# Second attention: scores and value products on plain float32 operands instead of split ones

## The chip, the cores and the metric

The program runs on one core of one Trainium2 chip. The metric is the device time of one execution in microseconds (us). TensorE is called PE below, its weight loads PEld; VectorE is DVE, ScalarE is ACT, GpSimd is POOL, SyncE is SP. TensorE's clock has two levels, 1.2 and 2.4 GHz; the profile gives the granted clock as a share of the higher one.

## The reference

64 sequences of 32 tokens with 512 features pass through two attention blocks and two linear layers with low-rank experts. The change concerns the second attention, which in the reference is, with 32 heads of 16 features:

```
q, k, v = (proj(w_q), proj(w_k), proj(w_v))
scores = jnp.einsum('bhqd,bhkd->bhqk', q, k) / jnp.sqrt(jnp.float32(D_K))
attn = jax.nn.softmax(scores, axis=-1)
out = jnp.einsum('bhqk,bhkd->bhqd', attn, v)
```

All of it is float32.

## The kernel before

The 2048 tokens are cut into 4 chunks of 512. Almost every matmul is made of three: an operand x is split into `x_hi`, its rounding to the shorter float32r format, and `x_lo = x - x_hi`, also in float32r, and the kernel adds hi·hi, hi·lo and lo·hi in PSUM (`three`, lines 433 to 437). ACT makes the `_hi` parts with a Copy (`copy`, line 728), POOL makes most `_lo` parts with a subtraction (`lo`, line 1407), and DVE makes the `_lo` parts of what it reads from PSUM. Weights arrive as pieces in three `raw` buffers and are split in the same way by ACT and POOL (`split_upto`), one piece after another; a piece's place in each engine's program is fixed by the calls of `refill`.

Each engine's instruction order is written out by hand; the engines meet at semaphores. Four PSUM banks form a ring that every projection passes through (`ring_order`, `opened`, `taken`); four more banks, `att`, hold attention scores.

The first attention takes the span's first 1344 us (32 steps). The second attention and the two linear layers take the rest, in 16 units: unit u handles one chunk c and one block hb of 8 heads, which lie as four row groups of 32 partitions (`quarter(r)`), each holding an even and an odd head (`q` = 0, 1). PE's order in a unit (`unit`, line 638) is: scores of the even heads (`scores2(u, 0)`), value products of the unit before (`values2(u - 1)`), scores of the odd heads (`scores2(u, 1)`), a turn of the values by four transposes on plain float32 data (`turn`, line 472), the projections sk, sq, sv of the next unit (36 matmuls of 128x512), and then, depending on hb, up to 84 more such matmuls of the output projection and the linear layers of an earlier chunk.

Scores and value products are small: K = 32 rows, 128 columns. Four of them, one for each row group, stand behind one another and run side by side in the four quarters of PE's rows; a timeline row shows them as one line "x4". A call of `scores2` has 4 tiles x 3 parts x 4 row groups = 48 matmuls (line 572), a call of `values2` has 4 x 2 x 3 x 4 = 96 (line 584). There are 32 calls of the first and 16 of the second.

Around them: ACT copies the scores out of `att` (`scores_out2`, four copies, tile sT), DVE turns them and does the softmax (`softmax_first2`, `softmax_second2`, tiles sc and pT), ACT does the exponential. Then the operands are split: ACT makes p_hi and POOL p_lo of the turned probabilities pT (`probs_hi`, `probs_lo2`), ACT makes k_hi and two q_hi (the queries times a 0/1 column, one for the even and one for the odd heads) from PSUM and DVE the lo parts (`keys_lo`, `queries_lo`), ACT makes v_hi and DVE v_lo of the turned values. `values2(u)` waits for both p_lo, the next `scores2` for the q_lo and k_lo.

Of the kernel before, what the change touches and what calls it, by code (L numbers as in the profile page):

```python
# [219 lines left out]
def build(nc, xT, pos, idx, idx_tile, mask, bias, consts, stream, outT, yT):  # L220
    with ExitStack() as ctx:
# [6 lines left out]
        def sems(names):  # L228
            return (sem(n) for n in names.split())
# [32 lines left out]
        with ExitStack() as second:  # L262
            k2_hi, k2_lo = (sb(n, [P, CT], F32R, second) for n in ("k2_hi", "k2_lo"))
            v2_hi, v2_lo = ([sb(f"{n}{q}", [P, TILES, P], F32R, second) for q in range(2)] for n in ("v2_hi", "v2_lo"))
            q2_hi, q2_lo = (sb(n, [P, 2, CT], F32R, second) for n in ("q2_hi", "q2_lo"))
# [3 lines left out]
            p2_hi, p2_lo = (sb(n, [P, 2, TILES * GROUP, T], F32R, second) for n in ("p2_hi", "p2_lo"))  # L269
# [31 lines left out]
        zeroed, q2_hi_ok, k2_hi_ok, v2_hi_ok, o2_act, o2_dve, o2_hi_ok, o2_ok, p2_ok = sems(  # L301
            "zeroed q2_hi_ok k2_hi_ok v2_hi_ok o2_act o2_dve o2_hi_ok o2_ok p2_ok")
# [127 lines left out]
        def _(pe):  # L430
# [130 lines left out]
            def scores2(u, q):  # L561

                for which in ("sq", "sk"):
                    taken((which, u))
                if u or q:
                    pe.wait_ge(s2_evac, u * 8 + q * 4)
                else:
                    pe.wait_ge(o_ok, STEPS * 4)
                for t in range(TILES):
                    for i, (k, x) in enumerate(((k2_hi, q2_hi), (k2_lo, q2_hi), (k2_hi, q2_lo))):  # L570
                        for r in range(GROUP):
                            ins = nc.tensor.matmul(att[:, r, tile(t)], k[quarter(r), tile(t)], x[quarter(r), q, tile(t)],  # L572
                                                   start=i == 0, stop=i == 2)
                ins.then_inc(s2_full, 1)

            def values2(u):
                out = [opened((f"pv{b}", u)) for b in range(BANKS)]
                pe.wait_ge(p2_ok, u * 2 + 2)
                taken(("svT", u))
                for t in range(TILES):  # L580
                    for q in range(2):
                        for i, (v, p) in enumerate(((v2_hi, p2_hi), (v2_lo, p2_hi), (v2_hi, p2_lo))):
                            for b in range(4):
                                ins = nc.tensor.matmul(out[b][:, tile(t)], v[q][quarter(b), t, :],  # L584
                                                       p[quarter(b), q, t * GROUP:(t + 1) * GROUP, :],
                                                       start=q == 0 and i == 0, stop=q == 1 and i == 2)
                                if (t, q, i) == (TILES - 1, 1, 2):
                                    full((f"pv{b}", u), ins)
# [135 lines left out]
        def _(act):  # L724
# [139 lines left out]
            def queries_out(u):  # L864
                out = full(("sq", u))
                for q in range(2):
                    copy(q2_hi[:, q, :], out[:, :], cst[:, C_EVEN + q:C_EVEN + q + 1]).then_inc(q2_hi_ok, 1)

            def keys_out(u):
                copy(k2_hi[:, :], full(("sk", u))[:, :]).then_inc(k2_hi_ok, 1)  # L870

# [13 lines left out]
            def turned_values(u):  # L885
                out = full(("svT", u))
                if u == 0:
                    act.wait_ge(zeroed, 4)
                for q in range(2):
                    copy(of_parity(v2_hi[q], q), turned_of_parity(out, q)).then_inc(v2_hi_ok, 1)  # L890
# [37 lines left out]
            def unit(u):  # L928
# [19 lines left out]
                probs_hi(soft2(u, 0), half(p2_hi, 0), half(pT2, 0))  # L948
                if u < UNITS - 1:
                    keys_out(u + 1)  # L950
                exponent(soft2(u, 1), half(sc2, 1), HD2 ** -0.5)
                if u < UNITS - 1:
                    queries_out(u + 1)
                    values_f("sv", u + 1)
                    refill("sq", u + 1)
                probs_hi(soft2(u, 1), half(p2_hi, 1), half(pT2, 1))
                if u < UNITS - 1:
                    refill("sv", u + 1)
# [40 lines left out]
            act.wait_ge(qk_ok, STEPS * 5)  # L999
            keys_out(0)  # L1000
            queries_out(0)
# [30 lines left out]
        def _(dve):  # L1032
# [171 lines left out]
            def queries_lo(u):  # L1204
                name = "sq", u
                dve.wait_ge(q2_hi_ok, u * 2 + 2)
                for q in range(2):
                    ins = stt(out=q2_lo[:, q, :], in0=ring[USE[name][0]][:, :], scalar=cst[:, C_EVEN + q:C_EVEN + q + 1],
                              in1=f(q2_hi[:, q, :]), op0=ALU.mult, op1=ALU.subtract)
                free(name, ins)  # L1210

            def keys_lo(u):
                name = "sk", u
                dve.wait_ge(k2_hi_ok, u + 1)
                free(name, tt(k2_lo[:, :], ring[USE[name][0]][:, :], f(k2_hi[:, :]), ALU.subtract))
# [18 lines left out]


            def values_lo2(u):
                name = "svT", u
                dve.wait_ge(v2_hi_ok, u * 2 + 2)
                for q in range(2):
                    ins = tt(of_parity(v2_lo[q], q), turned_of_parity(ring[USE[name][0]], q), f(of_parity(v2_hi[q], q)),  # L1240
                             ALU.subtract)
                free(name, ins)
# [74 lines left out]
            def unit(u, chain):  # L1317
# [17 lines left out]
                if u < UNITS - 1:  # L1335
                    keys_lo(u + 1)
                    queries_lo(u + 1)
                softmax_second2(u, 1)
                values_lo2(u)
# [34 lines left out]
            keys_lo(0)  # L1374
            queries_lo(0)
# [27 lines left out]
        def _(pool):  # L1403
# [72 lines left out]
            def probs_lo2(u, h):  # L1476
                pool.wait_ge(p_hi_ok, soft2(u, h) + 1)
                lo(half(p2_lo, h), half(pT2, h), half(p2_hi, h)).then_inc(p2_ok, 1)

            def unit(u):  # L1480
# [12 lines left out]
                probs_lo2(u, 0)  # L1493
                if u < UNITS - 1:
                    refill("sq", u + 1)
                probs_lo2(u, 1)
                if u < UNITS - 1:
                    refill("sv", u + 1)
# [24 lines left out]
            for x in (*v2_hi, *v2_lo):  # L1523
                nc.gpsimd.memset(f(x[:, :, :]), 0.0).then_inc(zeroed, 1)
# [110 lines left out]
```

## Time and profile before

| | us |
|---|---|
| median of 3 runs | 1921.55 (1920.84 to 1922.42) |
| the profiled execution's own time | 1917.7 |
| its span from first to last instruction | 1915.9 |
| PE busy, matmuls | 1805.2 (94%) |
| DVE busy | 1262.1 (66%) |
| POOL busy | 1056.2 (55%) |
| ACT busy | 852.8 (45%) |
| mean granted clock of PE | 0.957 |

Busy time of PE counts a matmul from its start to its modelled end, and these overlap: how long a stretch of matmuls takes is read from the starts. The chain of work that ended last is 77% PE. The difference between the profiled execution's time and its span, 1.8 us, lies before the first and behind the last instruction.

### The profile page before, as it was taken

What the parts mean: (1) busy time and instruction counts of PE and PEld (TensorE: products, weight loads), DVE (VectorE), ACT (ScalarE), POOL (GpSimd) and SP (SyncE); (2) the same over time, 40 slices, a digit from 0 to 9 for tenths busy, and PEclk for the clock granted to TensorE, in tenths of its full rate; (3) what the DMA queues carried; (4) which work ended last, traced back from release to release, by engine and by line L of the source; (5) the groups of instructions that cost most, each with busy time, mean ns of one, the idle gap of its engine ahead of it and who ended that gap; (6) DMA issues with size and microseconds to landing.
All of it is one profiled execution on the core that took longest, in us unless ns stands there. A gap on an engine that the chain in (4) does not pass through costs nothing.

```text
span 1915.9 us, 29807 instructions
## 1 busy us (share of the span) xinstructions
PE 1805.2 (94%) x11680; PEld 1489.1 (78%) x11680; DVE 1262.1 (66%) x1886; ACT 852.8 (45%) x1480; POOL 1056.2 (55%) x760
## 2 busy tenths in 40 slices
PE   6689999999999999999999999999878989899887
PEld 5568888878888887888888788887767778788776
DVE  4897767677767767767767767776455755564632
ACT  4335443434444343444444344434456656465521
POOL 6456565656565566566566566655444546436340
PEclk9899999999999999999999999999877989989989
DMA  5222332332333233233232333322322122223211
GB/s 174 61 71 87 93 94 83 89 101 85 91 98 90 74 92 103 87 100 93 82 90 83 99 103 89 87 86 78 94 66 66 55 84 66 94 66 90 97 42 44
DMA packets 77754, 164.11 MB, mean 86 GB/s; under 512 B 8880, under 2 KB 9136, under 8 KB 76720
## 3 DMA queue, kind: packets, MB, share of 16 engines
q1 hardware_dynamic: 77616, 162.21, 28.5%
q8 instruction: 94, 1.54, 0.3%
q14 instruction: 44, 0.36, 0.1%
HBM read 153.78 MB, written 8.39 MB: 85 GB/s over the span
## 4 chain that ended last, share of the span: by engine, by line
PE 77%; DVE 10%; POOL 4%; ACT 3%; issue 3%; DMA 2%; POOLq 0%; SPq 0%; DVEq 0%; ACTq 0%
PE ring L435 22%; PE ring L436 22%; PE ring L437 22%; PE att L507 2%; POOL w_lo L1407 2%; PE ring L584 2%; PE att L572 2%; PE att L435 2%; PE ring L472 2%; PE att L437 2%; PE att L436 1%; DMA raw<-in_stream 1%; ACT sT L728 1%; POOL act_lo L1407 1%; DVE sc L1155 1%
## 5 line engine op out<-in xcount | busy, mean ns | idle before, releaser
L1407 POOL TENSOR_TENSOR w_lo<-raw,w_hi 128x512 fp32r<-128x512 f32 (+1 forms) x472 | 696.4, 1489 | 364.0 <-ACT w_hi L728 363.7
L435 PE MATMUL ring<-act_hi,w_hi 128*128 128x512 f32 x1200 | 483.6, 403 | 25.6 <-POOL w_lo L1407 15.5
L436 PE MATMUL ring<-act_hi,w_lo 128*128 128x512 f32 x1200 | 476.4, 397 | 0.0
L437 PE MATMUL ring<-act_lo,w_hi 128*128 128x512 f32 x1200 | 474.8, 396 | 0.0
L728 ACT ACTIVATE w_hi<-raw 128x512 fp32r<-128x512 f32 (+1 forms) x472 | 308.4, 677 | 103.7 <-DMA raw<-in_stream 63.4
L1407 POOL TENSOR_TENSOR q_lo<-roping,q_hi 128x512 fp32r<-128x512 f32 x128 | 165.9, 1296 | 243.1 <-ACT q_hi L728 243.1
L435 PEld LDWEIGHTS ring<-act_hi,w_hi 128*128 128x128 f32 x1200 | 231.7, 193 | 78.4 <-issue 16.3
L435 PE MATMUL ring<-o_hi,w_hi 128*128 128x512 f32 x704 | 277.8, 395 | 11.0 <-DVE o_lo L1109 8.7
L436 PE MATMUL ring<-o_hi,w_lo 128*128 128x512 f32 x704 | 275.6, 391 | 0.0
L437 PE MATMUL ring<-o_lo,w_hi 128*128 128x512 f32 x704 | 275.5, 391 | 0.0
L728 ACT ACTIVATE q_hi<-roping 128x512 fp32r<-128x512 f32 x128 | 80.9, 632 | 425.3 <-DVE roping L1104 425.3
L437 PEld LDWEIGHTS ring<-act_lo,w_hi 128*128 128x128 f32 x1200 | 230.3, 192 | 50.0
L436 PEld LDWEIGHTS ring<-act_hi,w_lo 128*128 128x128 f32 x1200 | 231.1, 193 | 48.4
L1099 DVE TENSOR_TENSOR roping<-ring,cos_t 128x512 f32<-128x512 f32 x160 | 109.9, 687 | 163.3 <-PE ring L437 155.1
L728 ACT ACTIVATE sT<-att 32x512 f32<-32x512 f32 x256 | 150.5, 588 | 105.4 <-PE att L437 99.7
L1104 DVE TENSOR_TENSOR roping<-roping 128x512 f32<-128x512 f32 x160 | 174.3, 1089 | 17.4 <-DVE roping L1101 0.9
L435 PEld LDWEIGHTS ring<-o_hi,w_hi 128*128 128x128 f32 x704 | 132.6, 188 | 39.5 <-issue 9.1
L437 PEld LDWEIGHTS ring<-o_lo,w_hi 128*128 128x128 f32 x704 | 132.6, 188 | 28.0
L436 PEld LDWEIGHTS ring<-o_hi,w_lo 128*128 128x128 f32 x704 | 132.7, 188 | 27.7
L1100 DVE TENSOR_TENSOR roping<-ring,sin_t 64x512 f32<-64x512 f32 x160 | 110.9, 693 | 5.0
L1101 DVE TENSOR_TENSOR roping<-ring,sin_t 64x512 f32<-64x512 f32 x160 | 109.5, 684 | 4.9
L435 PE MATMUL ring<-h_hi,w_hi 128*128 128x512 f32 x240 | 98.3, 410 | 9.6 <-POOL h_lo L1407 7.5
(125 smaller groups left out, 2638.4 us busy)
## 6 DMA issues: line engine op xcount, KB each, us to landing
raw<-in_stream SPq DMA_DIRECT2D x232, 320.0 KB, 2.9
raw<-in_stream SPq DMA_DIRECT2D x240, 256.0 KB, 2.7
raw<-in_xT SPq DMA_DIRECT2D x16, 256.0 KB, 2.7
y_T<-y_acc SPq DMA_DIRECT2D x4, 1024.0 KB, 4.9
raw<-y_T SPq DMA_DIRECT2D x16, 256.0 KB, 3.1
x<-in_xT SPq DMA_DIRECT2D x16, 256.0 KB, 3.8
out_T<-x SPq DMA_DIRECT2D x3, 1024.0 KB, 6.3
out_T<-x SPq DMA_DIRECT2D x4, 256.0 KB, 2.1
```

The lines of the kernel that those rows point to most:

```text
L435: nc.tensor.matmul(out, w[0], x[0], start=start, stop=False)
L436: nc.tensor.matmul(out, w[1], x[0], start=False, stop=False)
L437: return nc.tensor.matmul(out, w[0], x[1], start=False, stop=stop)
L472: ins = nc.tensor.transpose(out[:, tile(t)], src(t), ident)
L507: ins = nc.tensor.matmul(att[:, b, tile(t)], v[quarter(b), t, :], p[quarter(b), heads, :], start=i == 0, stop=i == 2)
L572: ins = nc.tensor.matmul(att[:, r, tile(t)], k[quarter(r), tile(t)], x[quarter(r), q, tile(t)], start=i == 0, stop=i == 2)
L728: return nc.scalar.activation(out, in_, ACT.Copy, scale=scale)
L1099: tt(r_cos[:, half, :], out[:, :], cos_t[:, c, :], ALU.mult).then_inc(rope_part, 1)
L1100: tt(r_sin[0:64, half, :], out[64:128, :], sin_t[0:64, c, :], ALU.mult).then_inc(rope_part, 1)
L1101: free(name, tt(r_sin[64:128, half, :], out[0:64, :], sin_t[64:128, c, :], ALU.mult))
L1104: tt(r_cos[:, half, :], r_cos[:, half, :], r_sin[:, half, :], ALU.add).then_inc(rope_sum, 1)
L1407: return nc.gpsimd.tensor_tensor(out, whole, f(hi), ALU.subtract)
```

## The change

Queries, keys, values and probabilities of the second attention are no longer split. `k2_f`, `q2_f`, `v2_t` and `pT2` are plain float32 tiles, and each product is one matmul on them where three on float32r parts stood. DVE now makes the keys (a copy from PSUM) and the two queries (a multiplication by the 0/1 column) that ACT and DVE made together; ACT alone copies the turned values; the splits of the probabilities on ACT and POOL go. `values2` waits for pT itself. The core of the diff:

```diff
-                    for i, (k, x) in enumerate(((k2_hi, q2_hi), (k2_lo, q2_hi), (k2_hi, q2_lo))):
-                        for r in range(GROUP):
-                            ins = nc.tensor.matmul(att[:, r, tile(t)], k[quarter(r), tile(t)], x[quarter(r), q, tile(t)],
-                                                   start=i == 0, stop=i == 2)
+                    for r in range(GROUP):
+                        ins = nc.tensor.matmul(att[:, r, tile(t)], k2_f[quarter(r), tile(t)],
+                                               q2_f[quarter(r), q, tile(t)], start=True, stop=True)
...
-                pe.wait_ge(p2_ok, u * 2 + 2)
+                pe.wait_ge(pT_ok, soft2(u, 1) + 1)
...
-                        for i, (v, p) in enumerate(((v2_hi, p2_hi), (v2_lo, p2_hi), (v2_hi, p2_lo))):
-                            for b in range(4):
-                                ins = nc.tensor.matmul(out[b][:, tile(t)], v[q][quarter(b), t, :],
...
+                        for b in range(4):
+                            ins = nc.tensor.matmul(out[b][:, tile(t)], v2_t[q][quarter(b), t, :],
+                                                   pT2[quarter(b), q, t * GROUP:(t + 1) * GROUP, :],
+                                                   start=q == 0, stop=q == 1)
...
-                probs_hi(soft2(u, 0), half(p2_hi, 0), half(pT2, 0))
-                if u < UNITS - 1:
-                    keys_out(u + 1)
                 exponent(soft2(u, 1), half(sc2, 1), HD2 ** -0.5)
                 if u < UNITS - 1:
-                    queries_out(u + 1)
+                    refill("sq", u + 1)
                     values_f("sv", u + 1)
-                    refill("sq", u + 1)
-                probs_hi(soft2(u, 1), half(p2_hi, 1), half(pT2, 1))
-                if u < UNITS - 1:
                     refill("sv", u + 1)
...
-            def queries_lo(u):
+            def queries_out(u):
                 name = "sq", u
-                dve.wait_ge(q2_hi_ok, u * 2 + 2)
+                out = full(name)
                 for q in range(2):
-                    ins = stt(out=q2_lo[:, q, :], in0=ring[USE[name][0]][:, :], scalar=cst[:, C_EVEN + q:C_EVEN + q + 1],
-                              in1=f(q2_hi[:, q, :]), op0=ALU.mult, op1=ALU.subtract)
+                    ins = ts(q2_f[:, q, :], out[:, :], cst[:, C_EVEN + q:C_EVEN + q + 1], None, ALU.mult)
                 free(name, ins)
...
-                free(name, tt(k2_lo[:, :], ring[USE[name][0]][:, :], f(k2_hi[:, :]), ALU.subtract))
+                free(name, nc.vector.tensor_copy(k2_f[:, :], full(name)[:, :]))
...
-                probs_lo2(u, 0)
                 if u < UNITS - 1:
                     refill("sq", u + 1)
-                probs_lo2(u, 1)
-                if u < UNITS - 1:
                     refill("sv", u + 1)
```

PE, the end of a call of `values2` and the beginning of the `scores2` behind it, in the kernel before (names without buffer numbers; x4 are the four row groups of one part):

```order
L584 MATMUL ring<-p_hi,v_hi 128x128 x4
L584 MATMUL ring<-p_hi,v_lo 128x128 x4
L584 MATMUL ring<-p_lo,v_hi 128x128 x4
L572 MATMUL att<-q_hi,k_hi 128x128 x4
L572 MATMUL att<-q_hi,k_lo 128x128 x4
L572 MATMUL att<-q_lo,k_hi 128x128 x4
```

The same place and one unit's calls in the changed kernel:

```order
L569 MATMUL att<-q_f,k_f 128x128 x16
L580 MATMUL ring<-pT,v_t 128x128 x32
L569 MATMUL att<-q_f,k_f 128x128 x16
L470 MATMUL ring<-cst,v_f 128x128 x4
L433 MATMUL ring<-act_hi,w_hi 128x512
```

Of three rows x4 one is left: 16 matmuls in a call of `scores2` and 32 in one of `values2`, still four row groups in turn.

POOL, one unit of the kernel before, up to the first instruction of the next (line 1407 is `lo`):

```order
L1407 TENSOR_TENSOR o_lo<-o_f,o_hi 128x512
L1407 TENSOR_TENSOR p_lo<-pT,p_hi 128x512
L1407 TENSOR_TENSOR w_lo<-raw,w_hi 128x512 x2
L1407 TENSOR_TENSOR p_lo<-pT,p_hi 128x512
L1407 TENSOR_TENSOR act_lo<-raw,act_hi 128x512 x4
L1407 TENSOR_TENSOR w_lo<-raw,w_hi 128x512
L1407 TENSOR_TENSOR o_lo<-o_f,o_hi 128x512
```

and the same in the changed kernel:

```order
L1375 TENSOR_TENSOR o_lo<-o_f,o_hi 128x512
L1375 TENSOR_TENSOR w_lo<-raw,w_hi 128x512 x2
L1375 TENSOR_TENSOR act_lo<-raw,act_hi 128x512 x4
L1375 TENSOR_TENSOR w_lo<-raw,w_hi 128x512
L1375 TENSOR_TENSOR o_lo<-o_f,o_hi 128x512
```

The splits of weights and activations no longer stand behind a p_lo that waits for the softmax.

## Rows read from the trace of the kernel before

**Rows 1.** The page: span, and busy time of each engine.
```profile
span 1915.9 us, 29807 instructions
PE 1805.2 (94%) x11680; PEld 1489.1 (78%) x11680; DVE 1262.1 (66%) x1886; ACT 852.8 (45%) x1480; POOL 1056.2 (55%) x760
```

**Rows 2.** Windows: units and tail; engines' busy us (x instructions), clock, DMA share, GB/s.
```profile
1344.00:1816.00 472.00, 425.22 (x4279) 363.27 (x4280) 266.71 (x475) 266.07 (x472) 228.22 (x165) 0.88 0.26 79
1816.00:1916.00 100.00, 80.49 (x399) 63.70 (x397) 34.09 (x93) 21.23 (x38) 28.15 (x20) 0.88 0.12 41
```

**Rows 3.** Waits of PE in 1344 to 1816: us in total, times, longest.
```profile
PE att L572 <- ACT sT L728: 18.8, 9, 4.3
PE ring L584 <- POOL p_lo L1407: 15.3, 4, 3.8
PE ring L584 <- DVE act_lo L1310: 5.2, 1, 5.2
```

**Rows 4.** Timeline, clock 1.00: start, us from first start to last end, instructions.
```profile
1569.66 0.60 PE L472 MATMUL ring<-cst,lg 128*128 128x128 f32 x4
...
1570.35 0.28 PE L572 MATMUL att<-q_hi,k_lo 32*128 32x128 f32 x4
1570.40 0.20 PEld L572 LDWEIGHTS att<-q_lo,k_hi 32*128 32x128 f32 x4
1570.46 0.28 PE L572 MATMUL att<-q_lo,k_hi 32*128 32x128 f32 x4
1570.51 0.20 PEld L572 LDWEIGHTS att<-q_hi,k_hi 32*128 32x128 f32 x4
...
1574.15 0.28 PE L584 MATMUL ring<-p_lo,v_hi 32*128 32x128 f32 x4
```

**Rows 5.** The instructions of line 472: duration in ns, least, median, most.
```profile
L472 PE MATMUL ring<-cst,lg x32: 270/272/477, 1508.1 to 1893.3; 128*128 128x128 f32 x32
```

**Rows 6.** Timeline, clock 0.50, in a call of values2.
```profile
1381.93 0.45 PE L584 MATMUL ring<-p_lo,v_hi 32*128 32x128 f32 x4
1382.04 0.37 PEld L584 LDWEIGHTS ring<-p_hi,v_hi 32*128 32x128 f32 x4
1382.14 0.45 PE L584 MATMUL ring<-p_hi,v_hi 32*128 32x128 f32 x4
```

**Rows 7.** Windows over single stretches of PE; columns as in rows 2.
```profile
1376.00:1379.50 3.50, 1.58 (x49) 1.42 (x48) 2.93 (x7) 2.71 (x6) 2.25 (x2) 1.00 0.00 0
1381.20:1386.60 5.40, 5.13 (x96) 5.16 (x100) 0.00 (x0) 0.67 (x2) 1.25 (x2) 0.50 0.49 146
1389.90:1393.20 3.30, 3.30 (x10) 2.68 (x9) 2.47 (x6) 2.39 (x4) 0.00 (x0) 0.50 0.00 0
1486.40:1492.50 6.10, 5.79 (x194) 5.45 (x192) 1.98 (x3) 4.68 (x8) 6.10 (x6) 1.00 0.42 132
1731.50:1737.90 6.40, 5.27 (x174) 4.92 (x176) 1.90 (x3) 4.78 (x9) 6.40 (x6) 1.00 0.35 96
1738.00:1741.30 3.30, 3.30 (x35) 3.08 (x31) 2.50 (x5) 1.16 (x3) 0.99 (x1) 0.53 0.52 169
```

**Rows 8.** Groups of instructions: busy us, mean ns of one, idle before; removed ones, and a copy.
```profile
L728 ACT ACTIVATE p_hi<-pT 128x512 fp32r<-128x512 f32 x30 | 19.0, 633 | 17.5 <-DVE pT L1156 17.5
L728 ACT ACTIVATE q_hi<-ring,cst 128x512 fp32r<-128x512 f32 x30 | 18.8, 679 | 5.0 <-PE ring L437 5.0
L1407 POOL TENSOR_TENSOR p_lo<-pT,p_hi 128x512 fp32r<-128x512 f32 x30 | 44.9, 1498 | 1.1 <-ACT p_hi L728 1.0
L1208 DVE SCALAR_TENSOR_TENSOR q_lo<-ring,cst,q_hi 128x512 fp32r<-128x512 f32 x32 | 22.6, 747 | 25.6 <-ACT q_hi L728 25.6
L1118 DVE COPY y_acc<-ring 128x512 f32<-128x512 f32 x20 | 13.2, 676 | 0.0
```

**Rows 9.** Timeline: the softmax's end in unit 1 and the value products behind it.
```profile
1377.68 0.71 DVE L1156 STREAM_TRANSPOSE pT<-sc 128x512 f32<-128x512 f32 x1
...
1381.47 0.48 PE L584 MATMUL ring<-p_hi,v_hi 32*128 32x128 f32 x4 [3.81 <-POOL p_lo L1407]
```

More of the change, by code:

```diff
@@ L262, in build @@
         with ExitStack() as second:
-            k2_hi, k2_lo = (sb(n, [P, CT], F32R, second) for n in ("k2_hi", "k2_lo"))
-            v2_hi, v2_lo = ([sb(f"{n}{q}", [P, TILES, P], F32R, second) for q in range(2)] for n in ("v2_hi", "v2_lo"))
-            q2_hi, q2_lo = (sb(n, [P, 2, CT], F32R, second) for n in ("q2_hi", "q2_lo"))
+            k2_f = sb("k2_f", [P, CT], of=second)
+            v2_t = [sb(f"v2_t{q}", [P, TILES, P], of=second) for q in range(2)]
+            q2_f = sb("q2_f", [P, 2, CT], of=second)
             sT2 = sb("sT2", [P, TILES * GROUP, T], of=second)
@@ L268, in build @@
             sc2, pT2 = (sb(n, [P, 2, TILES * GROUP, T], of=second) for n in ("sc2", "pT2"))
-            p2_hi, p2_lo = (sb(n, [P, 2, TILES * GROUP, T], F32R, second) for n in ("p2_hi", "p2_lo"))
             act_hi.append(sb("act_hi2", [P, KC, CT], F32R, second))
@@ L300, in build @@
         s2_full, s2_evac, sT2_free = sems("s2_full s2_evac sT2_free")
-        zeroed, q2_hi_ok, k2_hi_ok, v2_hi_ok, o2_act, o2_dve, o2_hi_ok, o2_ok, p2_ok = sems(
-            "zeroed q2_hi_ok k2_hi_ok v2_hi_ok o2_act o2_dve o2_hi_ok o2_ok p2_ok")
+        zeroed, o2_act, o2_dve, o2_hi_ok, o2_ok = sems("zeroed o2_act o2_dve o2_hi_ok o2_ok")
         a1_hi_ok, a1_ok, a2_hi_ok, routing, d_ok, route_exp, gating, gate_ok, h2_hi_ok, h2_ok = sems(
@@ L581, in values2 @@
                     for q in range(2):
-                        for i, (v, p) in enumerate(((v2_hi, p2_hi), (v2_lo, p2_hi), (v2_hi, p2_lo))):
-                            for b in range(4):
-                                ins = nc.tensor.matmul(out[b][:, tile(t)], v[q][quarter(b), t, :],
[L585 to L588, printed above, removed]
+                        for b in range(4):
+                            ins = nc.tensor.matmul(out[b][:, tile(t)], v2_t[q][quarter(b), t, :],
+                                                   pT2[quarter(b), q, t * GROUP:(t + 1) * GROUP, :],
+                                                   start=q == 0, stop=q == 1)
+                            if (t, q) == (TILES - 1, 1):
+                                full((f"pv{b}", u), ins)
             def out2(j, c):
@@ L860, in step_end @@
                     refill("y3", s - 1)
[L864 to L870, printed above, removed]
             def attention_out2(u):
@@ L887, in turned_values @@
                 if u == 0:
-                    act.wait_ge(zeroed, 4)
+                    act.wait_ge(zeroed, 2)
                 for q in range(2):
-                    copy(of_parity(v2_hi[q], q), turned_of_parity(out, q)).then_inc(v2_hi_ok, 1)
+                    ins = copy(of_parity(v2_t[q], q), turned_of_parity(out, q))
+                ins.then_inc(ring_free[USE["svT", u][0]], 1)
             def residual_hi(j, c):
@@ L998, in _ @@
                     refill("b3", c - 1)
-            act.wait_ge(qk_ok, STEPS * 5)
-            keys_out(0)
-            queries_out(0)
             attention_out(STEPS - 1)
@@ L1200, in step, with keys_out @@
                     add_b(c - 1)
-            def queries_lo(u):
+            def queries_out(u):
                 name = "sq", u
-                dve.wait_ge(q2_hi_ok, u * 2 + 2)
+                out = full(name)
                 for q in range(2):
-                    ins = stt(out=q2_lo[:, q, :], in0=ring[USE[name][0]][:, :], scalar=cst[:, C_EVEN + q:C_EVEN + q + 1],
-                              in1=f(q2_hi[:, q, :]), op0=ALU.mult, op1=ALU.subtract)
+                    ins = ts(q2_f[:, q, :], out[:, :], cst[:, C_EVEN + q:C_EVEN + q + 1], None, ALU.mult)
                 free(name, ins)
-            def keys_lo(u):
+            def keys_out(u):
                 name = "sk", u
-                dve.wait_ge(k2_hi_ok, u + 1)
-                free(name, tt(k2_lo[:, :], ring[USE[name][0]][:, :], f(k2_hi[:, :]), ALU.subtract))
+                free(name, nc.vector.tensor_copy(k2_f[:, :], full(name)[:, :]))
             def attention_out2(u):
@@ L1233, in softmax_second2 @@
                 softmax_second(soft2(u, h), half(sc2, h), half(pT2, h))
[L1236 to L1242, printed above, removed]
             def add_residual(j, c):
@@ L1335, in unit @@
                 if u < UNITS - 1:
-                    keys_lo(u + 1)
-                    queries_lo(u + 1)
+                    keys_out(u + 1)
+                    queries_out(u + 1)
                 softmax_second2(u, 1)
-                values_lo2(u)
                 if c and hb == 0:
@@ L1373, in _ @@
             dve.wait_ge(qk_ok, STEPS * 5)
-            keys_lo(0)
-            queries_lo(0)
+            keys_out(0)
+            queries_out(0)
             attention_lo(STEPS - 1)
@@ L1474, in attention_lo2 @@
                 lo(o_lo[:, u % KC, :], o2_f[:, :], o_hi[:, u % KC, :]).then_inc(o2_ok, 1)
-            def probs_lo2(u, h):
-                pool.wait_ge(p_hi_ok, soft2(u, h) + 1)
-                lo(half(p2_lo, h), half(pT2, h), half(p2_hi, h)).then_inc(p2_ok, 1)
             def unit(u):
@@ L1522, in _ @@
                 step(s)
-            for x in (*v2_hi, *v2_lo):
-                nc.gpsimd.memset(f(x[:, :, :]), 0.0).then_inc(zeroed, 1)
+            for x in v2_t:
+                nc.gpsimd.memset(x[:, :, :], 0.0).then_inc(zeroed, 1)
             for which in ("sk", "sq", "sv"):
```

## The prediction

> **What bounds the kernel now.** I read the page first: PE is busy for 94% of the span, no other engine for more than 66% [rows 1], so the end is set by PE's own work and by what it waits for. Then the windows: the change touches the units from 1344 us on. There PE ran at a mean clock of 0.88 [rows 2], and it waited: 18.8 us for ACT's copies of the scores, 15.3 us for p_lo, 5.2 us for an act_lo [rows 3]. Then the timeline of the small products. At full clock the row of four that starts at 1570.35 and the one at 1574.15 are 34 rows apart, so four products side by side take 3.80 / 34 = 0.112 us, and loads and products take turns: load at 1570.40, product at 1570.46, load at 1570.51 [rows 4]. A quarter of PE's rows thus spends half of the 0.112 us on a load, 0.056, and half on its 128 columns. At half clock it is twice that: 1381.93, load at 1382.04, 1382.14 [rows 6]. Last, windows over single stretches show where the clock falls, below.
>
> A plain unit has 0.112 x 3 x 16 = 5.4 us of these products; all 256 groups of four products (32 calls of 4, 16 calls of 8) take 256 x 0.335 = 85.8 us at full clock.
>
> **The products.** 3072 matmuls become 1024, and the trace has no plain float32 product, so its price is bounded. Below: each runs like a split one, 0.112 us for four. Above: a plain product must multiply both parts of both operands, so two loads and, for each, both parts of the 128 columns; with nothing side by side that is four times two such parts. The nearest row for plain float32 data is the turn of line 472: four in 0.60 us, 0.272 us for one, so (0.60 - 0.272) / 3 = 0.109 us for 128 columns, twice the 0.056 of a split product [rows 4, 5]. A part with its load is then 0.056 + 0.109 = 0.165 us; all eight in a row are 1.32 us for four products.
>
> Between 0.112 and 1.32 I take 0.66 us, an estimate. The three rows that were one product stood four instructions apart, so that loads and products of all quarters ran together [rows 4]. Now both parts of a product belong to one instruction and follow each other on one quarter; the second load has to wait for the first part's columns, as it does in the rows. Products start in the order of the program there, so the next quarter can begin only beside the second part of the one before. That is one product per 0.165 us, 0.66 for four, 256 x 0.66 = 169.0 us: **+83 us at full clock**.
>
> The Trainium skill has two rules here. "FP8 and Floating Point Precision", section "TensorE Precision Notes", counts four passes for true float32: by that count, 4 x 0.112 = 0.45 us, the sum would be +28 us; that way is a rival below. "TensorE: Matmul & The Clock Gate", "Part 3: Packing small matmuls", lets a weight load overlap matmuls only where the row group differs, and matmuls start strictly in order: by that rule the parts of one product cannot overlap, and 0.66 stands. No row here shows it for plain operands.
>
> **The waits.** p_hi (0.63 us) and p_lo (1.50 us with its share of POOL's queue) [rows 8] go from the end of the softmax: pT was there at 1377.68 + 0.71 = 1378.39, the value products began at 1381.47 after a wait of 3.81 [rows 9]. Without the split they could begin 3.1 us earlier, and PE arrives 1.3 us later, since the scores ahead take 4 x 0.325 longer. The four waits go: **-15 us**. Each of the nine waits for ACT's copies stands between two calls of scores with the value products in between, which now take 8 x 0.325 = 2.6 us longer; the longest, 4.3, leaves 1.7: **-17 us**. The act_lo wait hangs on a `raw` buffer that POOL freed late, behind p_lo; it goes: **-5 us**. The other waits stay.
>
> **The other engines.** DVE's key copy costs about the 0.676 of a copy from PSUM and its query products 0.75 each at most, as the q_lo they replace [rows 8]; v_lo goes. They wait for PE's sk and sq now instead of ACT's q_hi, and the second softmax half queues behind them; it is ready 3.1 us earlier all the same, so this costs nothing while PE's stretch is longer than before. If that cover were gone, it would be 2.2 us a unit, under 35 in all. ACT's k_hi, q_hi and p_hi, some 3.2 us a unit, lay beside PE: nothing. `values_f` moves behind the refill of sq, one to three pieces; its reader, a turn, comes a whole unit's scores later: nothing. SP's DMAs are the same.
>
> **The clock.** Of 472 us at a mean of 0.88, 0.12 x 472 = 57 us of full-clock time are lost. PE has no matmul in 472 - 425 = 47 us of it; I count half of those as at half clock, which costs nothing there, 0.5 x 24 = 12; 45 is what the half clock now costs the units [rows 2]. Most falls come with a wait beside small products: in 1376 to 1379.5 the clock was full, in the value products after the wait it was half, and it came back only 3.3 us into the dense projections [rows 7]. Where small products stood for 6 us without a wait, 1486.4 to 1492.5, it held; with waits of 1.1 us, 1731.5 to 1737.9, it was half right after [rows 7]. If the clock held in the new kernel, these 45 us would come back nearly whole, and the sum would be 83 - 37 - 45 = +1 us.
>
> I take it that it does not hold. The new stretch of scores, values, scores is 16 x 0.66 = 10.6 us instead of 5.4, and in it each quarter streams columns for 0.218 of 0.66 us, before for 0.056 of 0.112: the array does less per us than in any stretch that held. In the rows the fall came between 3.5 and 5.2 us after small products began (1376 to 1379.5 still full, 1381.2 on half) or after 6.4 us (1731.5 to 1737.9) [rows 7]; I take 4.2, within the first. Then 6.4 us of each stretch run at half, +6.4; the turn, +0.4; 3.3 us of projections behind it at half, +1.65 [rows 7]. That is 8.45 us in each of 16 stretches: **+135 us**. The sum is 83 - 37 - 45 + 135 = +136 us. The profiled execution took 1917.7, 3.85 less than the median of the runs; the change is laid on the median: 1921.6 + 136 = 2057, rounded to **2055 us**. Its own range is 2025 to 2085: the fall after 6.4 us instead of 4.2 is 16 x 2.2 = 35 less, after 3.5 us 11 more, and half of the 37 of waits kept is 19 more.
>
> **Rivals.**
> 1. The clock holds: +1 us, about 1922. For it: the two halves of neighbouring products stream beside each other, PE has no wait in the stretch, and without waits the clock held. Against it: the thin use of the array. It decides if the stretch shows 1.00 throughout.
> 2. Faster: the quarters do run side by side, both parts of each overlapping other quarters, 2 x 0.165 = 0.33 us for four as now. Then PE's work is unchanged and shorter chains remain: -15 - 5 of waits, half of the 45 of clock, -43 at best, -20 at least: 1880 to 1902, say 1899. The point is whether four products start within 0.01 us, as they do now. Against it: both parts are one instruction.
> 3. Four passes at 0.45 us for four, the skill's count above: +28 us of products, -15 - 9 of waits, and of the clock's 45 nothing to all comes back: 1900 to 1926, say 1917.
> 4. Nothing side by side, 1.32 us for four: +252 us, less the waits, 2130 and more. For it: no row shows plain products in neighbouring quarters at once.
> 5. The clock falls in some stretches only, between 1930 and 2025.
>
> That the change does not do what it says is excluded by its instruction order, where the p_lo are gone.
>
> **The numbers.** Forecast 0.55, rival 1 0.14, rivals 2 and 3 0.16 together, rival 4 0.08, rival 5 0.07. Likeliest: 2055. The range has to take in the forecast, rivals 5 and 1 and the upper part of 2 and 3 to leave out no more than 2 in 10: 1900 to 2085. What a measurement here can tell from no change is about 0.2%, 3.8 us. Faster by more: 0.13 from rivals 2 and 3 and 0.05 from rival 1, 0.18. Within: 0.05 and 0.03, 0.08. Slower: 0.74.
>
> **What would show it.** Steps to check: four plain products at full clock 0.66 us from start to start; a values call of 5.3 us at full clock and 10.6 at half; no PE wait for p_lo and hardly one for sT; the clock half in the later part of every unit's stretch and a mean of some 0.75 in the units; DVE's new copies at 0.7 us. Wrong, if four products take 0.33 or 0.45 us, if they start one by one without overlap (1.3 us), or if the clock stays full through 10 us of them.

## The result, and the profile after

| | us |
|---|---|
| median before (4 runs) | 1921.99 (1920.84 to 1923.27) |
| median after (4 runs) | **1856.42** (1855.24 to 1857.78) |
| ratio, 95% interval | **0.966** (0.9645 to 0.9676) |

The kernel is 65.6 us faster. The forecast was 2055 us, and the range began at 1900: the prediction was wrong, its sign included. The page of the kernel after:

```profile
span 1854.4 us, 27612 instructions
PE 1745.0 (94%) x10656; PEld 1429.6 (77%) x10656; DVE 1258.9 (68%) x1854; ACT 808.3 (44%) x1400; POOL 1011.0 (55%) x726
```

Against [rows 1] the span is 61.5 us shorter, and PE is busy for 60.2 us less. POOL has lost its p_lo, ACT its p_hi, and neither was the bound. PE has only 1024 records fewer: 3072 split products had one record each, and of the 1024 plain ones each has two (the timeline below shows x32 for 16 products).

Windows from 1344 us, where the second attention begins, to the end of the span, first of the kernel before, then of the one after (us, then busy time and instructions of PE, PEld, DVE, ACT, POOL, then granted clock):

```profile
1344.00:1915.90 571.90, 505.71 (x4676) 426.97 (x4676) 300.80 (x567) 287.30 (x509) 256.37 (x185) 0.88 0.24 72
```
```profile
1344.00:1854.40 510.40, 443.48 (x3657) 365.80 (x3655) 299.88 (x538) 244.21 (x434) 210.91 (x153) 0.95 0.27 81
```

This pair is the key to all that follows. 571.9 - 505.7 = 66.2 us without a matmul before, 510.4 - 443.5 = 66.9 after: **in sum the waits gave nothing.** All 62 us came out of PE's busy time, and the clock stands at 0.95 where it was 0.88.

The same amount of waiting lies in other places. Those waits of PE after that the text below uses, from 1344 on (us in total, times, longest):

```profile
PE att L569 <- ACT sT L724: 31.6, 12, 6.3
PE ring L433 <- POOL h_lo L1375: 7.9, 3, 2.8
PE ring L580 <- DVE pT L1136: 6.1, 4, 2.0
PE ring L470 <- DVE o_f L1201: 2.8, 4, 1.0
PE att L569 <- DVE q_f L1188: 2.0, 2, 1.0
PE ring L580 <- DVE act_lo L1279: 1.7, 1, 1.7
```

The 15.3 us for p_lo of [rows 3] are gone, and a wait for pT of 6.1 has come in their place. The wait for act_lo fell from 5.2 to 1.7. But the wait for sT, which was to shrink from 18.8, grew to 31.6.

Now the products. Timeline of unit 7's first part at full clock, then of unit 2's behind a wait (start, us from the first start to the last end):

```profile
1513.20 1.17 PE L569 MATMUL att<-q_f,k_f 32*128 32x128 f32 x32
1515.01 2.07 PE L580 MATMUL ring<-pT,v_t 32*128 32x128 f32 x64 [0.64 <-issue]
1518.01 1.17 PE L569 MATMUL att<-q_f,k_f 32*128 32x128 f32 x32 [0.93 <-ACT sT L724]
...
1395.71 3.16 PE L580 MATMUL ring<-pT,v_t 32*128 32x128 f32 x64 [2.04 <-DVE pT L1136]
1398.56 1.74 PE L569 MATMUL att<-q_f,k_f 32*128 32x128 f32 x32
```

A call of scores, four sets of four plain products, takes 1.17 us, the end of the last one (0.27) included: (1.17 - 0.27) / 4 = 0.225 us a set, where the prediction had 0.66, and the split ones 0.335. A call of values is (2.07 - 0.27) / 8 = 0.225 as well. Behind the wait that ended at 1395.71 the value products ran at full clock at first, and then at half; windows over the same place:

```profile
1395.70:1396.30 0.60, 0.59 (x20) 0.60 (x24) 0.00 (x0) 0.47 (x1) 0.14 (x1) 1.00 0.84 253
1396.30:1399.60 3.30, 3.30 (x75) 3.30 (x72) 0.44 (x1) 0.48 (x1) 0.00 (x0) 0.53 0.42 133
1399.70:1401.00 1.30, 0.88 (x21) 0.72 (x16) 1.24 (x3) 0.59 (x2) 0.00 (x0) 0.93 0.02 6
```

Worked out from these mean clocks, the fall lies at about 1396.5 and the return at about 1399.9, an estimate: the clock came back within the second call of scores, among the plain products. In the kernel before, the fall of unit 1 lasted through the split value products and scores, and ended only 3.3 us into the dense projections [rows 7].

### The profile page after: what moved, and what is told of

Read it like the earlier page. It is cut to its first block, busy times and chain, and to the rows that moved or that the text cites. A ratio compares the mean times of both kernels' runs of the same rounds, so it can differ in the third digit from the quotient of the medians.

```text
span 1854.4 us, 27612 instructions
## 1 busy us (share of the span) xinstructions
PE 1745.0 (94%) x10656; PEld 1429.6 (77%) x10656; DVE 1258.9 (68%) x1854; ACT 808.3 (44%) x1400; POOL 1011.0 (55%) x726
## 4 chain that ended last, share of the span: by engine, by line
PE 77%; DVE 11%; ACT 3%; POOL 3%; issue 3%; DMA 2%; POOLq 0%; DVEq 0%; SPq 0%; ACTq 0%
PE ring L433 23%; PE ring L434 22%; PE ring L435 22%; PE att L505 2%; POOL w_lo L1375 2%; PE att L433 2%; PE att L435 2%; PE att L434 2%; ACT sT L724 1%; PE ring L470 1%; DMA raw<-in_stream 1%; DVE sc L1135 1%; PE att L569 1%; DVE sc L1118 1%; PE ring L580 1%
## 5 line engine op out<-in xcount | busy, mean ns | idle before, releaser
L433 PE MATMUL ring<-act_hi,w_hi 128*128 128x512 f32 x1200 | 478.8, 399 | 25.7 <-POOL w_lo L1375 17.1
L433 PEld LDWEIGHTS ring<-act_hi,w_hi 128*128 128x128 f32 x1200 | 228.3, 190 | 78.1 <-issue 17.3
L810 ACT ACTIVATE sc<-sc 128x512 f32<-128x512 f32 x64 | 40.5, 633 | 152.6 <-DVE sc L1118 152.6
```

What stands on the lines that cost most here:

```text
L433: nc.tensor.matmul(out, w[0], x[0], start=start, stop=False)
L810: nc.scalar.activation(s, s, ACT.Exp, scale=scale).then_inc(exp_ok, 1)
```

## The experiments

### What one small product costs, and what it does to the clock

Two programs with nothing but products, four row groups in turn unless said, each stretch behind 24 dense matmuls. Their core, with w weight and m moving columns, and x plain or split data (on one group, r runs over 1, 1, 1, 1; on two over 1, 2, 1, 2):

```python
for n, r in enumerate(range(GROUP)):
    mm(att[0:w, r, 0:m], x[quarter(r), 0, (i + n) % 4 * P:(i + n) % 4 * P + w],
       x[quarter(r), 1 + i % 2, (i % 4) * P:(i % 4) * P + m], start=True, stop=True)
```

> Computes nothing of the reference: x is copied to the output, and PE runs stretches of small products alone, each on a line of its own and behind 24 dense matmuls of 128x512, then four stretches behind a rest of some 6 us. K = 32 rows, four row groups in turn unless said. Theory L (the loads bound both kinds; a split product has one load of 128 columns, a plain one two, four groups load side by side in 0.11 us, the columns lie beside the loads): four split products 0.112 us, four plain 0.224 us at full clock; with only 64 moving columns still 0.112 and 0.224; with only 64 weight columns 0.056 to 0.07 and 0.112 to 0.14. Theory T (my prediction's: on one row group a load and its columns take turns, half of the time each): with 64 moving columns and with 64 weight columns the same, some 0.084 split and 0.168 plain. On a single row group, by L, four split products take 0.43 if only loads count, and 0.64 if load and columns exclude each other there; plain twice that. With 512 columns: if a plain product streams its columns twice, 0.43 for four; four times, 0.85; split 0.21. Clock, behind a rest: if plain products bring the clock up by themselves, their 96 sets take 22 to 26 us with a mean clock over 0.9, and 192 sets of split products stay at half clock (some 40 us, clock 0.5); if any products bring it up after some time, both show over 0.85.

Windows, each over one stretch. In this order: plain on four groups; plain on one group, its first part; plain on two groups; split on four; split on one; split with 64 moving columns; split with 64 weight columns; plain with 64 moving; plain with 64 weight columns; plain with 512 moving; split with 512 (the last two 24 sets, all others 48, the first part of one group 30 records). Columns: us, PE, PEld, ACT, POOL, clock:

```profile
42.14:53.07 10.93, 10.93 (x385) 10.81 (x385) 0.00 (x0) 0.00 (x0) 1.00 0.02 4
58.73:62.00 3.27, 3.27 (x30) 3.27 (x30) 0.00 (x0) 0.00 (x0) 1.00 0.00 0
144.79:166.42 21.63, 21.63 (x385) 21.51 (x384) 0.00 (x0) 0.00 (x0) 1.00 0.01 2
172.09:177.60 5.51, 5.51 (x194) 5.44 (x193) 0.00 (x0) 0.00 (x0) 1.00 0.01 3
183.27:221.85 38.58, 38.58 (x193) 38.46 (x192) 0.00 (x0) 0.00 (x0) 0.54 0.00 1
229.93:236.75 6.82, 6.82 (x194) 6.75 (x193) 0.00 (x0) 0.00 (x0) 0.79 0.02 5
244.24:247.27 3.03, 3.03 (x193) 2.96 (x192) 0.00 (x0) 0.00 (x0) 1.00 0.02 5
252.94:263.82 10.88, 10.88 (x386) 10.81 (x385) 0.00 (x0) 0.00 (x0) 1.00 0.02 5
269.48:280.12 10.64, 10.64 (x386) 10.47 (x385) 0.00 (x0) 0.00 (x0) 1.00 0.01 3
285.80:306.61 20.81, 20.81 (x193) 9.74 (x192) 0.00 (x0) 0.00 (x0) 1.00 0.00 1
312.29:317.98 5.69, 5.69 (x98) 4.67 (x97) 0.00 (x0) 0.00 (x0) 1.00 0.01 3
```

At full clock, the last one's end counted in, four products take:

| | split | plain |
|---|---|---|
| four groups, 128 weight and 128 moving columns | 5.51 / 48 = 0.115 | 10.93 / 48 = 0.228 |
| two groups | | 21.63 / 48 = 0.451 |
| one group | 38.58 x 0.54 / 48 = 0.434 | 3.27 / 30 x 8 = 0.872 |
| 64 moving columns | 6.82 x 0.79 / 48 = 0.112 | 0.227 |
| 64 weight columns | 0.063 | 0.222 |
| 512 moving columns | 0.237 | 20.81 / 24 = 0.867 |

Half the moving columns change nothing, so the turns of theory T (0.084 and 0.168) are out. Half the weight columns halve the split product: its weight load is its price, and its columns lie beside loads, on one row group as well (0.434 / 4 = 0.109 a product there, and not 0.16). A plain product did not follow theory L in one point: with 64 weight columns it still takes 0.222. By its time it streams its columns four times (0.867 for 512, where the split product has 0.237), and for 128 columns four passes take as long as two loads. The second program tests that:

> Computes nothing of the reference: x is copied to the output, and PE runs five stretches of 48 sets of four small products on four row groups, K = 32, each behind 24 dense matmuls. If a plain product takes the longer of two loads of its weight columns (0.107 for 128, 0.053 for 64) and four passes of its moving columns (0.053 for 128, 0.027 for 64, 0.107 for 256), sets of four take at full clock: weights 64 and moving 64: 0.112 us (5.4 us the stretch); weights 128, moving 256: 0.43 (20.6); weights 64, moving 256: 0.43; weights 128, moving 32: 0.224 (10.8); split with weights 64 and moving 64: 0.056 to 0.063 (2.7 to 3.0). If a fixed time of 0.22 a set bounded the plain products instead, the first stretch would take 10.7 too.

Windows: weights 64 and moving 64; 128 and 256; 64 and 256; 128 and 32; split with 64 and 64:

```profile
41.30:50.23 8.93, 6.21 (x386) 5.87 (x385) 0.00 (x0) 0.00 (x0) 1.00 0.02 4
55.90:76.83 20.93, 20.93 (x386) 19.58 (x385) 0.00 (x0) 0.00 (x0) 1.00 0.01 2
82.51:103.39 20.88, 20.88 (x386) 14.49 (x385) 0.00 (x0) 0.00 (x0) 1.00 0.01 2
109.07:126.33 17.26, 17.26 (x385) 17.20 (x385) 0.00 (x0) 0.00 (x0) 0.61 0.01 3
133.65:136.60 2.95, 2.95 (x193) 2.88 (x192) 0.00 (x0) 0.00 (x0) 1.00 0.03 6
```

With both halved, 6.21 us of busy time for 48 sets, 0.129 (15% above the 0.112 expected), so there is no fixed 0.22 (two gaps of 1.36 us in this stretch, in which PE waited for nothing that the profile shows, are left out). With 256 moving columns 0.435 with either weight width; with 32 moving columns 17.26 x 0.61 / 48 = 0.219. So **four small products on four row groups take the longer of their loads and their passes**: split one load and one pass, plain two loads and four passes. Three split products are three loads, a plain one two: 0.335 against 0.225 in the two kernels.

The Trainium skill, "TensorE: Matmul & The Clock Gate", section "LDWEIGHTS (loading the stationary operand)", gives P / 1.2 ns for P weight columns, 107 ns for 128. The rows agree at full clock (0.109 a split product on one group); by the page's figure two loads are an estimate of 0.213 us, and four plain products take 0.225.

The clock behind a rest of some 6 us: plain products, 96 sets; split ones, 192 sets; 96 split products over all 128 rows; 96 dense matmuls of 128x512:

```profile
376.56:400.15 23.59, 23.59 (x769) 23.47 (x769) 0.00 (x0) 0.00 (x0) 0.91 0.02 4
412.63:453.79 41.16, 41.16 (x769) 41.04 (x769) 0.00 (x0) 0.00 (x0) 0.50 0.01 2
468.78:489.33 20.55, 20.55 (x97) 20.55 (x97) 0.00 (x0) 0.00 (x0) 0.50 0.00 1
503.62:527.20 23.58, 23.58 (x96) 19.13 (x96) 0.00 (x0) 0.00 (x0) 0.93 0.00 1
```

Plain products brought the clock up much as dense matmuls did. Split products of 128 columns stayed at half for 41 us, and stayed there when they used all rows (20.6 us).

The kind alone does not decide it, though. Two plain forms lost the clock, one row group from the first program and 32 moving columns from the second, each at its end:

```profile
65.00:136.88 71.88, 71.88 (x338) 71.66 (x337) 0.00 (x0) 0.00 (x0) 0.50 0.00 0
115.00:126.33 11.33, 11.33 (x216) 11.27 (x213) 0.00 (x0) 0.00 (x0) 0.50 0.01 3
```

And the dense matmuls of 128x512 that brought it up are split ones. What is shown holds for the form that the kernel uses, 128 weight and 128 moving columns on four row groups.

### The length alone: every second tile's products twice

```diff
-                for t in range(TILES):
+                for t in (0, 1, 1, 2, 3, 3):
```

in `scores2`, and the same in `values2` (both value parts of a tile again).

> The kernel after the change with every second tile's products of the second attention done twice (same results), so that a call of scores has 24 and one of values 48 plain products in place of 16 and 32: the small products are again as long as before the change, all else stays. If the gain is 256 sets x 0.111 us of shorter products plus a clock that the plain products bring up: +29 us of products, less up to 10 us of the waits for sT that the longer values call covers, so +19 to +29: 1875 to 1886 us, mean clock of the units still 0.95 or more. If the length of the stretch decides the clock (the step of my prediction by which it falls in every stretch): the clock of the units falls back to some 0.88 and the time to 1900 or more. If the products are not what the time hangs on: within 5 us of 1856.

1861.55 us (1861.35 to 1863.07), ratio 0.9692 (0.9675 to 0.971). The products are as long as before the change, 256 x 0.112 = 28.7 us longer at full clock, and the kernel is only 5 us slower than the one after. That is nearer to the end "not what the time hangs on" than to my own +19 to +29.

```profile
1344.00:1859.60 515.60, 464.93 (x4676) 387.61 (x4676) 299.23 (x536) 243.64 (x433) 210.93 (x153) 0.97 0.26 80
PE att L569 <- ACT sT L724: 17.7, 8, 5.9
```

PE's busy time grew by 464.93 - 443.48 = 21.5 us (so the clock, at 0.97, gave some 7 of the 28.7 back), and the time without a matmul fell from 66.9 to 50.7. The wait for sT is 17.7 again. Shorter products had mostly turned into waiting.

### The chain alone: the probabilities' split kept as dead work

```diff
-                pe.wait_ge(pT_ok, soft2(u, 1) + 1)
+                pe.wait_ge(p2_ok, u * 2 + 2)
```

with `probs_hi` on ACT and `probs_lo2` on POOL at their old places.

> The kernel after the change, where ACT still makes p_hi and POOL p_lo of the probabilities at the places they had before; nobody reads them, but the value products wait for them. It gives back the chain softmax, p_hi, p_lo alone. Theory (that chain's waits and the half clock behind them were part of the loss): PE waits for p_lo of some 10 to 20 us come back, and some us of half clock, so +10 to +25: 1866 to 1881 us. Rival (the sT waits just change places with them, since PE's next scores wait for ACT in any case): within 4 us of 1856.

1877.06 us (1875.12 to 1877.76), 20.6 above the kernel after: as the theory had it. With every second tile padded as well, so that only the kind of product is left of the change on PE:

> The two runs before this in one: the kernel after the change with every second tile's products done twice and with the dead split of the probabilities, for which the value products wait. PE's small products are now as long as before the change and the chain to them is the old one; what is left of the change on PE is the kind of product. If the kind decides by the clock: 1877 plus the 5 us that the padding cost alone, up to 12, so 1880 to 1889 us, some 35 to 40 under the kernel before, with a mean clock of 0.94 or more in the units where before had 0.88. If the clock follows from the waits and the length of the stretch instead: clock near 0.88 and 1905 us or more.

1887.43 us (1885.9 to 1889.75), ratio 0.9826 (0.981 to 0.9841). First the dead split alone, then with the padding:

```profile
1344.00:1875.70 531.70, 450.45 (x3652) 372.08 (x3652) 300.38 (x535) 260.75 (x465) 252.46 (x185) 0.94 0.25 78
PE att L570 <- ACT sT L725: 32.5, 12, 6.8
PE ring L581 <- POOL p_lo L1379: 14.1, 4, 4.0
```
```profile
1344.00:1885.70 541.70, 475.15 (x4656) 396.45 (x4650) 300.15 (x535) 259.24 (x463) 252.54 (x185) 0.95 0.25 76
PE att L570 <- ACT sT L725: 20.3, 8, 5.5
PE ring L581 <- POOL p_lo L1379: 12.4, 4, 3.6
```

The padded one answers the main question. Its waits are those of before almost one by one (sT 20.3 against 18.8, p_lo 12.4 against 15.3), its time without a matmul is 541.7 - 475.2 = 66.5 against 66.2, its products are as long. Still it is 34.5 us faster, and the whole 30 us by which its span is shorter lie in PE's busy time at a clock of 0.95 in place of 0.88. Here the clock does not follow from the waits, nor from the length, but from the kind of product. (This run also lacks the hi and lo copies of keys, queries and values, which no run put back alone. In sum they did not act through waits, as the time without a matmul is the same; that they shifted where the waits lie is not excluded. A run below tests only which engine makes the plain copies of keys and queries.)

So the spans can be taken apart in three steps, from before over this run and the padded one to the kernel after:

| step | span | PE busy | no matmul |
|---|---|---|---|
| plain products of the same length | -30.2 | -30.6 | +0.4 |
| p_hi and p_lo out of the chain | -26.1 | -10.2 | -15.9 |
| products shorter | -5.2 | -21.5 | +16.3 |

The sizes depend on the order: with the chain in place, the shorter products give 10.4 us (1887.43 to 1877.06), without it 5.1; and the chain is worth 25.9 us with the longer products and 20.6 with the shorter ones.

### One half of the change alone

Scores plain, values and probabilities split as before:

> Only the scores on plain operands; values and probabilities are split as before the change, and the value products wait for p_lo. If plain products bring the clock up and split ones do not: the value products behind a wait stay at half clock, those of the scores behind them bring it back at the latest, so part of the clock's loss goes: 1880 to 1905 us. If the clock depended on waits alone: the waits for p_lo are all there, and it stays above 1910.

1888.73 us (1886.94 to 1890.52), inside what was expected. And values plain, scores split:

> Only values and probabilities on plain operands; the scores stay split, with ACT's hi parts of keys and queries and DVE's lo parts as before the change. The chain of p_hi and p_lo is gone. Theory: nearly the whole gain is here, since the waits fall in and right ahead of the value products, which then run plain: 1856 to 1875 us. Rival (both kinds of product share the gain by their counts, half each): about 1889.

1873.83 us (1871.38 to 1876.41), at the upper end of the theory's range. Windows to the end, first with the scores plain, then with the values plain:

```profile
1344.00:1888.70 544.70, 475.15 (x4148) 395.97 (x4143) 309.03 (x567) 260.10 (x464) 252.99 (x185) 0.91 0.25 76
```
```profile
1344.00:1869.60 525.60, 465.39 (x4164) 388.52 (x4160) 299.46 (x535) 267.31 (x477) 211.92 (x153) 0.93 0.26 79
```

-33 and -48 us alone, -65.6 together. Even with every wait for p_lo in place (14.1 us) plain scores raise the clock from 0.88 to 0.91. The values bring more, as the chain goes with them, but not nearly all.

### Who copies keys and queries

```diff
-                    keys_out(u + 1)
-                    queries_out(u + 1)
                 softmax_second2(u, 1)
```

on DVE, and the three copies on ACT, where it made k_hi and q_hi before.

> The kernel after the change with keys and queries copied by ACT at the places where it copied the hi parts before, in place of DVE. Theory (who copies is worth nothing, as the copies lie beside PE's dense matmuls): 1851 to 1861 us. Rival 1 (ACT, which PE waits for with sT, gets three copies of some 0.6 us more per unit, and these waits grow by 10 us or more): 1866 or more. Rival 2 (DVE's softmax comes sooner without the copies): faster by 5 us or more.

1855.02 us (1853.13 to 1857.84), ratio 0.9656 (0.9637 to 0.9675): no difference to the kernel after that can be told. Both carry these copies beside PE's dense matmuls.

### Moving the routing out of the way

Five of the twelve waits for sT stand in units that follow a routing step.

```diff
-                if c and hb in (1, 3):
-                    route(hb // 2, c - 1)
...
                 scores_out2(u, 0)
+                if u and (u - 1) // KC and (u - 1) % KC in (1, 3):
+                    route((u - 1) % KC // 2, (u - 1) // KC - 1)
```

> The kernel after the change, with ACT's small exponential of the routing (route) moved from the end of a unit to behind the next unit's first copies of scores; nothing else. Five of the twelve waits of PE for sT (3.2 to 4.2 us, at 1487, 1540, 1604, 1659 and 1722) lie behind it, as ACT waits there for DVE's routing chain. Theory: each falls to 1 to 1.5 us, about -11, and four half-clock stretches of 3.4 us with them, -5 or so: 1838 to 1848 us. Rival (the gates come later by it and PE waits for the gate turns instead, or DVE's chain holds the softmax): within 4 us of 1856, or slower.

1857.75 us (1854.44 to 1860.47), no gain. The waits moved:

```profile
PE ring L470 <- DVE o_f L1202: 17.3, 10, 3.4
PE att L569 <- ACT sT L724: 15.7, 11, 5.7
```

sT fell from 31.6 to 15.7, and o_f rose from 2.8 to 17.3: DVE's routing chain stood ahead of its copies of o_f, which free the bank that PE's next turn needs. Next DVE's second part of the routing (a new `gates`) and ACT's `route` went behind the copies of o_f, and PE's `turn_gates` behind the next projections; each `base` product of layer 0 also moved one ahead of its `up`:

> The kernel after the change with the routing taken out of the way of the attention on three engines: DVE and ACT finish the routing (exponential and gates) behind the next unit's first copies of scores and DVE's copies of o_f, and PE turns the gates behind the next projections instead of ahead of them; the products are untouched. Moving ACT's part alone only moved PE's wait from sT (31.6 to 15.7) to o_f (2.8 to 17.3), as DVE's part still stood ahead of its copies of o_f. Theory: with both moved, some 14 us of waits and 5 to 8 us of half clock go: 1833 to 1843 us. Rival (the low-rank products then wait for their gates in POOL's queue, at up): within 6 us of 1856.

1860.22 us (1857.69 to 1860.71): the rival. PE now waited for the gated hidden values, whose ACT and POOL parts I had put behind `refill("sv", u + 1)`, and so behind four loads of y:

```profile
PE ring L433 <- POOL h_lo L1390: 20.3, 5, 6.2
PE att L569 <- ACT sT L726: 17.0, 10, 8.1
```

```diff
                     values_f("sv", u + 1)
+                if c and hb == 2:
+                    hidden2(0, c - 1)
+                if u < UNITS - 1:
                     refill("sv", u + 1)
-                if c and hb == 2:
-                    hidden2(0, c - 1)
```

on ACT (and the same for layer 1), the like on POOL, and DVE's `gated` ahead of `softmax_second2(u, 1)`:

> The run before this with three steps put elsewhere: ACT's and POOL's hi and lo parts of the gated hidden values now stand ahead of the refill of sv (where four loads of y held them and with them PE, which waited 20.3 us in all for h_lo, twice 6.2), and DVE's gating ahead of the second softmax half. Theory: the waits for h_lo fall to some 8 us as in the kernel after the change, those for sT stay near 17, and some us of half clock go: 1838 to 1850 us. Rival (the hidden values' parts now hold the loads of y, whose readers come late in turn): within 5 us of 1860.

**1842.98 us** (1841.04 to 1846.8), ratio **0.9587** (0.9573 to 0.9601): faster than both kernels, 13 us under the one after the change.

```profile
1344.00:1845.00 501.00, 441.99 (x3651) 361.82 (x3644) 290.53 (x535) 243.91 (x432) 210.06 (x153) 0.96 0.27 82
PE att L569 <- ACT sT L726: 17.4, 12, 7.4
PE ring L433 <- POOL h_lo L1391: 7.9, 3, 2.8
PE ring L470 <- DVE o_f L1206: 6.1, 9, 1.2
```

PE's busy time is that of after within 1.5 us; the time without a matmul fell from 66.9 to 59.0.

## Why the prediction was wrong

**The products: +83 forecast, -28.7 at full clock measured.** This is the step that failed first. I took "loads and products take turns" on a row group from starts that alternate every 0.056 us [rows 4]. The starts do alternate, but what sets the 0.112 is the load; the columns lie beside it, as the stretch with 64 moving columns shows. From the turns came 0.165 us for a part with its load, 0.33 for a product on one group; measured there is 0.872 / 4 = 0.218. The second error was larger: that the next quarter could begin only beside the second part of the one before. Four groups take 0.228 where one product takes 0.218, so the quarters run fully side by side. The mechanism of rival 2 was the right one, with 0.33 where 0.225 was due.

Two rules stood there. The Trainium skill, "TensorE: Matmul & The Clock Gate", "Part 3: Packing small matmuls", overlaps a load only where the row group differs; the run does not agree: on one group, split products follow every 0.109 us, the load alone. Nor did 0.66 follow from that rule, as I had written: it puts the parts of one product in turn and leaves the four quarters side by side, which is the 0.33 of rival 2. The four passes of the Trainium skill, "FP8 and Floating Point Precision", "TensorE Precision Notes", do agree: 0.867 us for 512 columns, where split products take 0.237. I had priced a pass at 0.112, a whole split product with its load, while 128 columns are 0.867 / 16 = 0.054 in a pass.

**The clock: a fall in each of 16 stretches forecast, 0.88 to 0.95 measured.** The +135 us rested on the long stretch that 0.66 gave and on an array that does less in it; the first of these did not come. The padded run shows that length alone does no harm: as long as before, its clock is 0.97; and 10.93 us of plain products alone ran at 1.00 throughout, which the prediction had named as a sign of being wrong. The time of the fall was misread as well. I dated it 3.5 to 5.2 us after small products began, from a stretch in which PE was waiting:

```profile
1379.50:1380.00 0.50, 0.00 (x0) 0.00 (x0) 0.00 (x0) 0.50 (x2) 0.50 (x2) 0.81 0.83 82
```

The clock fell at about 1379.8, without a matmul, in the wait of 3.81 us of [rows 9]; so the row said nothing of a long stretch without waits, to which I applied it 16 times. Behind a wait the clock did still fall in the kernel after; new is that plain products bring it back themselves. The 45 us that I put on the half clock as what could come back was a fair size, and about 33 came back (62.2 us less busy time, 28.7 of them from shorter products): 30 by the kind of product and some 10 with the chain, less the 7 that the shorter products lost again.

**The waits: -37 forecast, about 0 in sum measured.** p_lo went (-15), but a wait for pT came (+6), and act_lo went only in part (5.2 to 1.7). For sT I had -17 because the value products ahead would be longer; they became shorter, and the same rule took the other sign: +13. With the products padded the 17.7 are back, so the rule holds and its input was wrong.

**The other engines: nothing forecast, nothing seen.** DVE's copies cost nothing that shows in the time, as the run with ACT's copies says; PE waits 2.0 us in all for q_f. What POOL's and ACT's relief is worth apart from the chain was not tested: the dead split puts both back.

**The range.** Its lower end took rivals 2 and 3 with their clock half back and their products no shorter than before. Rival 3's own terms, with all of the 45 us back, come to 1921.6 + 28 - 24 - 45 = 1881, where the prediction has 1900. No rival had shorter products, although the lower bound of the price, 0.112, allowed it: the bound stood in the text, but no case was worked out from it.

What stays open: why the clock treats the two kinds so differently. The rows show only in which forms it fell or rose, and that plain products can lose it too.

## What to carry to other kernels

Price a small matmul by the longer of its loads and its passes, not by their sum, and find out which it is by halving each: here one plain float32 product replaces three split ones at two thirds of their time, as it loads twice and not three times. Where the granted clock is low, look at which kind of product stands behind the waits, and measure that very form: the same waits and the same length cost 30 us less with products that bring the clock back. And a shorter stretch on the bounding engine pays only as far as nothing else is late there (5 to 10 us of 28.7 here); moving the late work paid only when every engine in its chain had been moved.

## What was unexpected of the hardware

- A weight load lies beside the columns of the product before even on the same row group: 0.109 us a split product there, against 0.16 for load and columns in turn.
- A plain product gains nothing from half the weight columns (0.222) nor from half the moving columns (0.227), only from both (0.129): its two loads and its four passes take about the same time at 128 by 128.
- Split products of 128 columns behind a rest ran at a mean clock of 0.50, for 41 us on four row groups and for 20.6 us on all rows; plain ones of the same size on four row groups had a mean of 0.91 over 24 us. On one row group plain ones fell to 0.50 too.
